# Softmax probabilities split in SBUF and turned by a DMA transpose, with the value products three row tiles behind the scores

**Trace summary.** One profiled execution on the slowest core, in us unless ns is written; L12 is line 12 of the kernel. 1 busy time (PEld: TensorE's weight loads), 2 busy tenths in 40 slices (PEclk: granted clock), 3 DMA queues, 4 the chain that ended last, 5 costly groups with the idle time before them and its releaser, 6 DMA issues.

```text
span 1203.5 us, 29695 instructions
## 1 busy us (share of the span) xinstructions
PE 1135.8 (94%) x10704; PEld 928.8 (77%) x10705; DVE 873.8 (73%) x1782; ACT 457.4 (38%) x855; POOL 384.9 (32%) x237
## 2 busy tenths in 40 slices
PE   2989999999999999999999999999999993999996
PEld 1967797779777977797779777977887772899985
DVE  6998757875777577758775877587658777667664
ACT  5433343334333333334343334333343343334432
POOL 1599555640520151015102500251000001355442
PEclk9999999999999999999999999999999995999998
DMA  8600323211200120012001200120008014432322
GB/s 288 268 1 0 102 83 111 73 70 45 88 17 0 45 88 17 0 45 88 17 0 47 86 17 1 53 79 18 1 3 343 5 70 165 152 55 44 48 49 24
DMA packets 33843, 81.36 MB, mean 68 GB/s; under 512 B 2986, under 2 KB 22674, under 8 KB 32636
## 3 DMA queue, kind: packets, MB, share of 16 engines
q1 hardware_dynamic: 23612, 56.18, 13.6%
q0 software_dynamic: 10176, 24.39, 7.5%
HBM read 56.94 MB, written 23.61 MB: 67 GB/s over the span
## 4 chain that ended last, share of the span: by engine, by line
PE 92%; DVE 3%; DMA 2%; issue 1%; ACT 1%; SPq 0%; POOLq 0%; DVEq 0%
PE ps L959 82%; PE ps L1033 9%; DMA arena<-yn_rows_dram,arena 1%; DMA arena<-in_L_gnn_Wk_dram 1%; DVE arena L624 1%; DVE arena L649 1%; ACT arena L505 1%; PE ps L1126 1%; DVE arena L843 0%; DVE arena L740 0%; DMA out_dram<-arena 0%; DVE arena L642 0%; PE ps L1093 0%; POOLq L81 0%; DVE arena L797 0%
## 5 line engine op out<-in xcount | busy, mean ns | idle before, releaser
L959 PE MATMUL ps<-arena 128*128 128x256 f16 (+7 forms) x9474 | 1031.4, 270 | 18.4 <-DVE arena L649 5.3
L959 PEld LDWEIGHTS ps<-arena 128*128 128x128 f16 (+2 forms) x9474 | 808.4, 98 | 206.9 <-issue 17.3
L505 ACT ACTIVATE arena<-ps 128x512 f16<-128x512 f32 (+6 forms) x401 | 231.6, 628 | 314.8 <-PE ps L1033 191.4
L527 ACT ACTIVATE arena<-arena,shift 128x1354 f32<-128x1354 f32 x88 | 125.5, 1426 | 286.6 <-DVE shift L673 286.6
L434 POOL TENSOR_TENSOR arena<-arena,wscale 128x1024 f32<-128x1024 f32 x32 | 60.3, 1884 | 449.8 <-DMA arena<-in_L_ffn_W_dram 347.1
L659 DVE SCALAR_TENSOR_TENSOR arena<-ps,arena 128x512 f32<-128x512 f32 (+1 forms) x264 | 163.8, 620 | 51.6 <-PE ps L959 50.4
L678 DVE SCALAR_TENSOR_TENSOR arena<-ps,arena 128x512 f16<-128x512 f32 (+1 forms) x264 | 154.3, 639 | 21.4 <-ACT arena L505 13.2
L740 DVE SCALAR_TENSOR_TENSOR arena<-ps,arena 128x678 f16<-128x678 f32 (+3 forms) x120 | 108.8, 915 | 82.3 <-ACT arena L505 82.3
L666 DVE TENSOR_REDUCE chunkmax<-arena 128x1 f32<-128x512 f32 (+1 forms) x264 | 163.6, 620 | 6.3
L1033 PEld LDWEIGHTS ps<-ident,arena 128*128 128x128 f32 (+1 forms) x968 | 108.4, 142 | 21.6 <-DVE arena L740 5.1
L1033 PE MATMUL ps<-ident,arena 128*128 128x128 f32 (+1 forms) x968 | 117.4, 270 | 5.5 <-DVE arena L740 4.6
(11 more groups left out here) (134 smaller groups left out, 350.2 us busy)
## 6 DMA issues: line engine op xcount, KB each, us to landing
arena<-in_L_ffn_W_dram SPq DMA_DIRECT2D x32, 512.0 KB, 4.3
w_split_dram<-arena POOLq DMA_DIRECT2D x32, 512.0 KB, 4.7
arena<-w_split_dram SPq DMA_DIRECT2D x8, 2048.0 KB, 11.9
arena<-in_adj_dram SPq DMA_DIRECT2D x1, 4062.0 KB, 13.7
arena<-in_L_gnn_Wk_dram SPq DMA_DIRECT2D x4, 512.0 KB, 8.7
arena<-in_L_gnn_Wq_dram SPq DMA_DIRECT2D x4, 512.0 KB, 11.9
arena<-in_L_gnn_Wv_dram SPq DMA_DIRECT2D x4, 512.0 KB, 14.8
arena<-in_L_gnn_Wout_dram SPq DMA_DIRECT2D x8, 256.0 KB, 2.8
```

What stands on the lines that cost most here:

```text
L505: return A.activation(dst, src, ACT.Copy, scale=scale)
L527: A.activation(prob[:, 0:N], logits, ACT.Exp, bias=shift[:], scale=1.0 / HALF, accum_out=col(sums, t)).then_inc(s["exp_done"], 1)
L959: last = M.matmul(dst, lhs(a), rhs(b), start=start and n == 0, stop=stop and n == 2)
```

**Old kernel.**

| what | value |
|---|---|
| time, median of 3 runs | 1204.89 us (1204.73 to 1206.25) |
| time of the profiled execution | 1205.46 us |
| its span | 1203.5 us |
| mean granted TensorE clock, as a share of full speed | 0.983 |
| TensorE matmul (PE) busy | 1135.8 us, 94% |
| TensorE weight load (PEld) busy | 928.8 us, 77% |
| VectorE (DVE) busy | 873.8 us, 73% |
| ScalarE (ACT) busy | 457.4 us, 38% |
| GpSimd (POOL) busy | 384.9 us, 32% |
| chain that ended last, share on PE | 92% |

**Task.**

```python
def _L0_gnn_ref(x, spatial_encoding, edge_encoding, Wq, Wk, Wv, Wout):   # x 1354 x 256
    h = Wq.shape[1] // d                                                # 8 heads of 256
    q = (x @ Wq).reshape(h, n, d)                                       # k and v likewise
    a = jnp.einsum('hnd,hmd->hnm', q, k) * scale
    a = a + spatial_encoding + edge_encoding                            # both are adj
    mask = spatial_encoding == 0.0
    a = jnp.where(mask, -1000000.0, a)
    a = jax.nn.softmax(a, axis=-1)
    a = jnp.where(mask, 0.0, a)
    out = jnp.einsum('hnm,hmd->hnd', a, v)
    ...
    return out @ Wout
x = x + _L0_gnn_ref(_layernorm(x, axis=-1), adj, adj, L0_gnn_Wq, L0_gnn_Wk, L0_gnn_Wv, L0_gnn_Wout)
x = x + _L0_ffn_ref(_layernorm(x, axis=-1)[None], ...)[0]   # 8 experts, top 2, 256 -> 1024 -> 256
```

**Change tried.** The transposes on TensorE, their PSUM banks and the three-way evictions go. ScalarE copies `prob` to the fp16 high row of `prow` in SBUF, VectorE subtracts to give the low row, and one DMA transpose issued from SyncE's queue turns both rows (128 x 2816 fp16, in blocks of 128 x 128) into one of two `probT` buffers, which share their memory with `vT`. `prob` and `prow` have one buffer each. The factor 2^12 of the probabilities moves into the exponential's bias (`LN_P`). Scores fill three adjacent banks out of two alternating sets, and logits and row maximum are one instruction each over 1354 columns. The value products of tile t stand behind the scores of tile t + 3; those of the last three tiles of a head stand between projections of the next head. VectorE makes the mask of `bias` and GpSimd adds it. The expert weights are loaded piece by piece between the transposes, and all loops over row tiles are written out.

```diff
+            def turn(h, t):
+
+                i = h * T + t
+                sp.wait_ge(s["p_lo"], i + 1)
+                if t < 2:
+                    sp.wait_ge(s["proj_done"], GROUPS * (h + 1))
+                else:
+                    sp.wait_ge(s["av_done"], i - 1)
+                sp.dma_start_transpose(probT[:, i % 2, :, :].rearrange("p s (c n) -> p (s c) n", n=P),
+                                       prow.rearrange("p s n -> p (s n)")).then_inc(s["turned"], 16)
+            sp.wait_ge(s["prob_pad"], 1)
+            for h in range(H - 1):
+                for t in range(T):
+                    i = h * T + t
+                    if i >= 8 and i % 2 == 0 and (i - 8) // 2 < 4 * E:
+                        expert_piece((i - 8) // 2)
+                    turn(h, t)
+                    if t == 2:
+                        wout(h + 1)
+                    if i == T * (H - 1) - 2:
+                        sp.wait_ge(s["piece_stored"], 16 * 4 * E)
+                        sp.dma_start(wg_sb, Wg.rearrange("(f p) e -> p f e", p=P)).then_inc(s["gate_in"], 16)
+                        sp.dma_start(bgbc, bg.partition_broadcast(P)).then_inc(s["gate_in"], 16)
...
@@ -524,32 +539,47 @@
             def probs(h, t):
                 i = h * T + t
                 act.wait_ge(s["shift_ready"], i + 1)
+                if i > 0:
+                    act.wait_ge(s["p_lo"], i)
                 A.activation(prob[:, 0:N], logits, ACT.Exp, bias=shift[:], scale=1.0 / HALF,
                              accum_out=col(sums, t)).then_inc(s["exp_done"], 1)
 
-            def probs_hi(i):
-                for g_, (c0, k) in enumerate(PG):
-                    act.wait_ge(s["t_done"], 3 * i + g_ + 1)
-                    copy(probT[:, 0, c0 * P:(c0 + k) * P], ps[:, T_BANK + g_, 0:k * P], S_P).then_inc(s["p_hi"], 1)
+            def probs_hi(h, t):
+                i = h * T + t
+                act.wait_ge(s["exp_done"], i + 1)
+                if i > 0:
+                    act.wait_ge(s["turned"], 16 * i)
+                copy(prow[:, 0, 0:N], prob[:, 0:N], 1.0).then_inc(s["p_hi"], 1)
+
+            def group(h, k):
+                act.wait_ge(s["proj_done"], GROUPS * h + k + 1)
+                dst, src, scale = group_io(k, 0)
+                copy(dst, src, scale).then_inc(s["proj_hi"], 1)
             def head(h, first=False, last=False):
-                for k in range(GROUPS):
+                group(h, 0)
+                if not first:
+                    probs(h - 1, T - 1)
+                group(h, 1)
+                if not first:
+                    probs_hi(h - 1, T - 1)
+                for k in range(2, 8):
                     if k == 4 and first:
                         weights_hi(range(8, 12))
-                    if k == 8:
-                        act.wait_ge(s["wo_loaded"], 16 * h + 16)
-                        copy(wo_s[:, 0, :, :], wo_in, S_W).then_inc(s["wo_hi"], 1)
-                    if k == 12:
-                        probs(h, 0)
-                    act.wait_ge(s["proj_done"], GROUPS * h + k + 1)
-                    dst, src, scale = group_io(k, 0)
-                    copy(dst, src, scale).then_inc(s["proj_hi"], 1)
-                with act.Fori(0, T - 1) as t:
-                    i = t + h * T
-                    probs_hi(i)
-
-                    probs(h, t + 1)
-                probs_hi(h * T + T - 1)
+                    group(h, k)
+                act.wait_ge(s["wo_loaded"], 16 * h + 16)
+                copy(wo_s[:, 0, :, :], wo_in, S_W).then_inc(s["wo_hi"], 1)
+                group(h, 8)
+                group(h, 9)
+                probs(h, 0)
+                group(h, 10)
+                group(h, 11)
+                probs_hi(h, 0)
+                for k in range(12, GROUPS):
+                    group(h, k)
+                for t in range(1, T if last else T - 1):
+                    probs(h, t)
+                    probs_hi(h, t)
...
-            def row_logits(h, t, c):
+            def row_logits(h, t):
 
                 i = h * T + t
-                c0, w = CH[c]
-                dve.wait_ge(s["qk_done"], 3 * i + c + 1)
-                if c == 0:
-                    dve.wait_ge(s["masks_ready"], t + 1)
-                V.scalar_tensor_tensor(logits[:, c0:c0 + w], ps[:, S_BANK[c], 0:w], HALF / S_LOGIT,
-                                       bias[:, bass.ds(t, 1), c0:c0 + w].rearrange("p t n -> p (t n)"),
+                dve.wait_ge(s["qk_done"], i + 1)
+                dve.wait_ge(s["masks_ready"], t + 1)
+                if i > 0:
+                    dve.wait_ge(s["exp_done"], i)
+                V.scalar_tensor_tensor(logits, flat[:, 512 * S_BANK[t % 2]:512 * S_BANK[t % 2] + N], HALF / S_LOGIT, bias[:, t, :],
                                        ALU.mult, ALU.add).then_inc(s["logits_done"], 1)
             def row_shift(h, t):
                 i = h * T + t
-                dve.wait_ge(s["chunkmax_done"], 3 * i + 3)
-                V.tensor_reduce(col(rowmax, t), chunkmax[:, 0:3], AX.X, ALU.max).then_inc(s["rowmax_ready"], 1)
+                dve.wait_ge(s["logits_done"], i + 1)
+                V.tensor_reduce(col(rowmax, t), logits, AX.X, ALU.max).then_inc(s["rowmax_ready"], 1)
                 dve.wait_ge(s["rowmax_ready"], i + 1)
-                V.tensor_scalar(shift[:], col(rowmax, t), -1.0 / HALF, None, ALU.mult).then_inc(s["shift_ready"], 1)
-
-            def probs_lo(i, g_):
-                c0, k = PG[g_]
-                dve.wait_ge(s["p_hi"], 3 * i + g_ + 1)
-                V.scalar_tensor_tensor(probT[:, 1, c0 * P:(c0 + k) * P], ps[:, T_BANK + g_, 0:k * P], S_P,
-                                       probT[:, 0, c0 * P:(c0 + k) * P], ALU.mult, ALU.subtract).then_inc(s["p_lo"], 1)
+                V.tensor_scalar(shift[:], col(rowmax, t), -1.0 / HALF, LN_P, ALU.mult, ALU.add).then_inc(s["shift_ready"], 1)
+
+            def probs_lo(h, t):
+                i = h * T + t
+                dve.wait_ge(s["p_hi"], i + 1)
+                V.tensor_tensor(prow[:, 1, 0:N], prob[:, 0:N], prow[:, 0, 0:N], ALU.subtract).then_inc(s["p_lo"], 1)
...
+                    mask_part(1)
+                group(h, 6)
+                group(h, 7)
+                dve.wait_ge(s["wo_hi"], h + 1)
+                V.scalar_tensor_tensor(wo_s[:, 1, :, :], wo_in, S_W, wo_s[:, 0, :, :], ALU.mult, ALU.subtract).then_inc(s["wo_free"], 1)
+                row_logits(h, 0)
+                group(h, 8)
+                row_shift(h, 0)
+                for k in range(9, 12):
+                    group(h, k)
+                probs_lo(h, 0)
+                if first:
+                    mask_part(2)
+                    dve.wait_ge(s["xp_loaded"], 32)
+                    V.tensor_scalar(acc[:, :, :], acc[:, :, :], S_ACC, None, ALU.mult).then_inc(s["acc_done"], 1)
+                for k in range(12, GROUPS):
+                    group(h, k)
...
-                    row_stats("2", T - 2)
+                    gather_rows(h, T - 3)
+                    stats2(T - 3)
-                elif not first and k == 2:
-                    pe.wait_ge(s["p_lo"], 3 * T * h)
-                elif not first:
+                if k == 0 and not first:
+                    pe.wait_ge(s["proj_lo"], GROUPS * h - 1)
+                    pe.wait_ge(s["logits_done"], T * h - 1)
+                elif k in (1, 2) and not first:
+                    pe.wait_ge(s["logits_done"], T * h)
+                elif 3 <= k < 8:
+                    pe.wait_ge(s["proj_lo"], GROUPS * h + k - 2)
+                elif k == 8 and not first:
                     pe.wait_ge(s["acc_done"], T * h + 1)
+                elif k == 9:
+                    pe.wait_ge(s["proj_lo"], GROUPS * h + 7)
+                elif k >= 10:
+                    pe.wait_ge(s["proj_lo"], GROUPS * h + k - 1)
...
+            def scores(h, t):
+
+                if t == 0:
+                    pe.wait_ge(s["proj_lo"], GROUPS * h + 8)
+                elif t == 1:
+                    pe.wait_ge(s["proj_lo"], GROUPS * h + 14)
+                else:
+                    pe.wait_ge(s["logits_done"], T * h + t - 1)
+                for c, (c0, w) in enumerate(CH):
+                    for ft in range(DT):
+                        last = three(ps[:, S_BANK[t % 2] + c, 0:w], lambda a: qT[:, a, ft, t * P:(t + 1) * P],
+                                     lambda b: kT[:, b, ft, c0:c0 + w], ft == 0, ft == DT - 1)
                 last.then_inc(s["qk_done"], 1)
-
             def attend(h, t):
                 i = h * T + t
-                pe.wait_ge(s["acc_done"], i + 1)
-                for g_, (c0, n) in enumerate(PG):
-                    pe.wait_ge(s["p_lo"], 3 * i + g_ + 1)
-                    for c in range(c0, c0 + n):
-                        k = P if c < T - 1 else TAIL
-                        last = three(ps[:, O_BANK, 0:D], lambda a: probT[0:k, a, c * P:(c + 1) * P],
-                                     lambda b: vo[0:k, b, c, :], c == 0, c == T - 1)
```

(253 more changed lines are left out.)

14 lines of the change are left out of this document (2 added, 12 removed).

**Effect.** The edit cost 7.0% of the run time.

The changed kernel takes 1289.19 us (median of 4 runs, 1287.9 to 1290.32) against 1204.81 us: a ratio of 1.0697 with a 95% interval of 1.0679 to 1.0716, slower by 84 us.

What follows compares the result with a forecast made beforehand. TensorE bounded attention before; afterwards a single-buffer ring of 7.4 us a row tile would: 46 + 9 x 7.4 = 112.4 us a head against 118.7, eight heads saving about 50 us, so 1150 us, range 1105 to 1330 us.

Steps and rivals of the forecast that it cites:

- the ring: Attention row tiles, through single buffers: transpose 4.3 us, ScalarE copy 1.33, VectorE subtraction 1.55, hand-overs 0.2; 7.4 us a row tile.
- That TensorE bounds the attention stage before the change: Attention stage before the change: TensorE sets the time, 8.24 us a row tile and 118.7 us a head, without notable idle time.
- 12.7 us of transposes a head: TensorE in attention: transposes removed from each head, which would leave 106 us; 102 us over eight heads, floor near 1103 us.
- The transpose in the ring: DMA transpose of 704 KB per row tile: taken as 4.3 us; 5.4 by the slope of plain loads, less if quicker inside SBUF.
- The ring's other terms: Row tile, besides the transpose: ScalarE copy of the high row 1.33 us, VectorE subtraction for the low row 1.55, hand-overs 0.2.
- The forecast's own break-even: DMA transpose in a row tile: the change neither gains nor loses at a transpose of 5.0 us.
- the argument that a transfer inside SBUF is quicker than a load: DMA transpose of a row tile: would take less than 5.4 us if transfers inside SBUF are quicker; 4.3 us was taken.
- The second ring: Row tile: exponential 1.6 us, logits 1.6, maximum 1.6, shift 0.2, low row 1.55 and hand-overs; about 7.1 us whatever the transpose takes.
- The rest of a head: Each head outside nine paced steps: about 46 us, of which 43 us TensorE work filling the remainder and 3 us start.
- That start and end stay as they are: Start of the kernel and expert stage: claimed to stay as they are.
- The forecast's way to slower: Attention: turned blocks move in small pieces, transpose 7 us, 10.1 us a row tile, head 137, kernel about 1350; slower overall 0.42.

**Why the prediction was wrong.**

**The main cause.** The transposed probabilities come back through one SBUF row: its high part can be written only when the previous tile has been turned. Transpose 5.17, high part 1.34, low part 1.58 and hand-overs 0.13 make 8.22 us a row tile. TensorE needs about 7.04 us for a tile without transposes and needed 8.24 with them, so the ring takes back the whole 1.20 us that was removed. With a second row and the same transposes the kernel took 1202.1 us in place of 1289.2. An undisturbed ring of 8.22 us alone would leave a row tile as long as before; the kernel is slower than 1204.8 us because transfers and GpSimd's work lengthen the ring (8.73 us is the mean pace of the eight heads), and because the projections, the start and the last head got longer, as told below.

**That TensorE bounds the attention stage before the change, and the ring would set the pace after it: right.** The forecast named 12.7 us of transposes a head as the most that could be won, and took the ring, not TensorE, for the pace. TensorE's busy time fell from 1135.8 to 1069.7 us, while the span grew from 1203.5 to 1286.2, and its share of the chain fell from 92% to 29%.

**The transpose in the ring was mis-sized: this step failed first.** The ring's other terms, 1.33 us for the high row, 1.55 for the low row and 0.2 of hand-overs, were right within 0.1 us. The forecast put the transpose at 4.3 us, the landing time of a plain load of 512 KB, where the step between loads of 256 and 512 KB would have given 5.4. It measured 5.2 us median and 5.17 undisturbed. The pace became 8.43 us a tile (average over nine rings of an undisturbed head) where 7.4 was forecast: 9.3 us a head. The forecast's own break-even, a transpose of 5.0 us, was passed. A plain copy of the same 704 KB between the same buffers landed in 3.9 us, and the kernel with it took 1216.8 us; so the argument that a transfer inside SBUF is quicker than a load held for a copy and not for a transpose. The second ring, which the forecast put at about 7.1 us, measured 6.57 with two rows and stays below TensorE's 7.04. The transpose's issue alone occupies its queue for 3.4 us, against 0.47 for the copy. With half the columns turned it landed in 3.6 us and the kernel took 1199.0 us. The Trainium skill, page Advanced Engine Details and Errata, section X-Bar Transpose (TRN2), says that transpose DMAs there are as fast as regular ones; the measurement here differs, 5.2 against 3.9 us, and decides.

**The rest of a head, outside the nine row tiles that the ring paces: forecast 46 us, measured 48.9.** The forecast took TensorE's work in the projections as running without waits. In the new order q's last group is evicted just ahead of the first scores (a wait of 1.72 us) and v's last group just ahead of its product with Wout (1.81 us), and fewer bank pairs alternate (0.46, 0.48 and 0.41 us); which wait is due to what is read from the kernel's text. In the kernel before, with the v projections on two bank pairs in place of four and the first scores waiting for the last of them, the time rose from 1205.7 to 1224.7 us.

**That start and end stay as they are: wrong.** The start grew by 8.1 us; its timeline has such waits for evictions of 1.93, 1.92, 0.49 and 1.81 us. The last head's row tiles grew by 21.2 us. There three loads of expert weights of 2048 KB each are issued between two transposes; the chain of waits shows the next transpose:

```profile
983.81 5.38 DMA arena<-arena
...
992.24 16.07 DMA arena<-arena
...
1011.35 5.17 DMA arena<-arena
```

It took 10.9 us more than an undisturbed one, and the products waited 11.92 us for it. With the plain copy in place of the transpose, the chain shows at the same place

```profile
934.65 16.85 DMA arena<-arena
```

so the delay is not one of transposing. TensorE's granted clock was 0.50 of full speed (1.2 GHz, the lower of its two levels) from 1005 to 1010 us, after 8.5 us without products, and 1.00 again from 1015; the next three row tiles of products took 24.2 us, where 7.04 us each would be 21.1. At the end of that head no projections stand between the last products, which wait 4.44, 2.79 and 4.44 us for their transposes. That the loads cause the 16.07 us is read from their order in the trace; no run moved them.

**The range and the odds.** The forecast's way to slower, a transpose of 7 us because the turned blocks move in small pieces and a kernel near 1350 us, had the right side and the right ring; its 7 us were 5.2. The packets under 512 B, 253611 with the transpose and 4394 with the copy, go with the small pieces, but don't show that these cost the time. A term that no measurement stood for, and of which 1 us adds 9 us a head, should have been taken at the 5.4 us that the two load sizes give: with 5.2 the same sum gives a ring of 8.3 us, a head of 121 us and about 1220 us. The further 69 us are the evictions, the start, the last head and rings lengthened by other transfers and by GpSimd's work, which no term stood for; they were not divided by runs.

**Why the ring's removal still isn't the full gain.** With two rows the pace mean is 7.29 us, near TensorE's 7.04, yet the kernel is only 0.3% faster than before (ratio 0.9969, 0.995 to 0.9987). TensorE then waits by the trace 39.0 us for evictions of projections and 49.5 us for transposes, 11.7 of them once behind the expert loads in the last head. These two, 88.5 us, are most of the 102 us that eight heads without transposes could have won. VectorE's work, which comes ahead of each transpose, was lengthened too: 29 of its 88 norm instructions ran beside a tensor operation of GpSimd and took 1.89 us on average in place of 0.16. No run took GpSimd's work away, so what this costs the kernel stays open.

**What to carry to other kernels.**

When work moves from the busiest engine to a side path, add up the ring through its smallest buffer (transfer, then each rewrite of the buffer) and compare it with what the engine will need after the change, not with what it needs now. Here 8.22 us stood against 7.04, and a second buffer was worth 87 us. Measure a transfer of the same kind and size in isolation before building on it: 1.3 us of it, from the transpose to the plain copy, was worth 72 us of kernel time.

**What the runs showed of the hardware.**

- A DMA transpose of 128 x 2816 fp16 takes 3.4 us to issue and lands 5.2 us after its start (medians of 88); 128 x 1408 takes 1.39 us to issue and lands in 3.6; a plain copy of the larger size 0.47 and 3.9.
- A VectorE instruction with two inputs in SBUF can be held up while GpSimd works on tensors. In the changed kernel the same one-column instruction (L709) takes 0.16 us in 54 of 88 cases, all with no GpSimd tensor operation running, and 1.94 us on average (1.66 to 3.04) in the 34 cases with one. The reciprocal just before it, with one input, stays at 0.16 us beside GpSimd's work as well. The timeline shows one of each:

```profile
483.31 1.88 POOL L449 TENSOR_TENSOR arena<-arena,wscale 128x1024 f32<-128x1024 f32 x1 [17.34 <-DMA arena<-in_L_ffn_W_dram]
483.50 1.71 DVE L709 SCALAR_TENSOR_TENSOR norm<-rowmax,recip 128x1 f32<-128x1 f32 x1
...
491.72 0.16 DVE L709 SCALAR_TENSOR_TENSOR norm<-rowmax,recip 128x1 f32<-128x1 f32 x1
```

  The first ends when the GpSimd operation does, within 0.02 us. The Trainium skill, page GPSIMD Engine Reference, section 1. Specifications, says that GpSimd's way into SBUF is shared with VectorE and contended by instructions with two SBUF inputs; the trace agrees. The low part of the probabilities, read from PSUM before, now has two SBUF inputs and is such an instruction: with two rows one took 3.00 us where 1.56 is usual:

```profile
484.28 1.56 DVE L705 TENSOR_TENSOR arena<-arena 128x1354 f16<-128x1354 f32 x1
...
490.55 1.89 POOL L454 TENSOR_TENSOR arena<-arena,zero 128x1024 f16<-128x1024 f32 x1
490.86 3.00 DVE L705 TENSOR_TENSOR arena<-arena 128x1354 f16<-128x1354 f32 x1
```
